# The order in which the row maxima of a causal softmax are taken

## The edit

The order of the twelve entries of `A_BLOCKS` is another. The set is the same, the half-0 entries still come before the half-1 entries, and entries 4 to 7 keep their places. Entries 0 to 3 had the widths 512, 384, 256, 128 and have 128, 256, 384, 512; so have entries 8 to 11.

```diff
 B_BLOCKS = [(c, j) for c in range(2) for j in range(4 * c + 4)]
-A_BLOCKS = [(3, 0), (2, 0), (1, 0), (0, 0), (4, 0), (5, 0), (6, 0), (7, 0), (7, 1), (6, 1), (5, 1), (4, 1)]
+A_BLOCKS = [(0, 0), (1, 0), (2, 0), (3, 0), (4, 0), (5, 0), (6, 0), (7, 0), (4, 1), (5, 1), (6, 1), (7, 1)]
```

## The program it belongs to

```python
q = q * cos + _rotate_half(q) * sin
k = k * cos + _rotate_half(k) * sin
att = jnp.einsum('bhtd,bhsd->bhts', q, k) * scale
att = jnp.where(causal, att, jnp.finfo(att.dtype).min)
att = jax.nn.softmax(att, axis=-1)
y = jnp.einsum('bhts,bhsd->bhtd', att, v)
```

## The kernel as it stood

| | before |
|---|---|
| time, median of 3 (us) | 676.28 |
| lowest to highest (us) | 669.39 to 679.84 |
| profiled execution's own time (us) | 664.29 |
| its span (us) | 662.5 |
| its mean granted TensorE clock | 0.953 |
| PE busy | 593.2 us, 90% |
| DVE busy | 486.6 us, 73% |
| ACT busy | 346.0 us, 52% |

### One profiled run, no edit

One profiled execution on the slowest core, in us unless ns is written; L12 is line 12 of the kernel. 1 busy time (PEld: TensorE's weight loads), 2 busy tenths in 40 slices (PEclk: granted clock), 3 DMA queues, 4 the chain that ended last, 5 costly groups with the idle time before them and its releaser, 6 DMA issues. The chain is left out here.

```text
span 662.5 us, 12384 instructions
## 1 busy us (share of the span) xinstructions
PE 593.2 (90%) x4284; PEld 415.7 (63%) x4284; DVE 486.6 (73%) x1503; ACT 346.0 (52%) x711; POOL 177.9 (27%) x340
## 2 busy tenths in 40 slices
PE   1986778989998977999999999998999997999997
PEld 0775666778887865654545454544454545888987
DVE  5589886687778767878787888779888422876764
ACT  3845336423224462567777767666777774223221
POOL 7673446320013544641414111113120000000000
PEclk9999879999989997569999999999999997999999
DMA  8000000043332200000000000000000002234332
GB/s 291 5 0 1 1 0 1 4 139 118 94 101 81 82 33 0 1 1 1 1 2 2 1 2 1 1 1 2 1 1 1 1 1 66 92 120 128 111 120 75
DMA packets 18669, 27.98 MB, mean 42 GB/s; under 512 B 2984, under 2 KB 7208, under 8 KB 18608
## 3 DMA queue, kind: packets, MB, share of 16 engines
q1 hardware_dynamic: 17888, 25.85, 12.3%
q10 hardware_dynamic: 720, 1.34, 0.7%
HBM read 25.85 MB, written 1.33 MB: 41 GB/s over the span
## 5 line engine op out<-in xcount | busy, mean ns | idle before, releaser
L825 ACT ACTIVATE arena<-bank 128x512 f32<-128x512 f32 (+3 forms) x384 | 166.2, 496 | 67.1 <-PE bank L1652 46.8
L1674 PE MATMUL bank<-kza,qta 64*128 64x512 f32 (+3 forms) x384 | 137.8, 442 | 7.7 <-DVE work L1198 3.5
L1195 DVE CUSTOM_DVE_ANT_0 bank<-bank,mask_qk 128x512 f32<-128x512 f32 (+3 forms) x256 | 119.2, 518 | 30.6 <-PE bank L1674 30.2
L1640 PE MATMUL bank<-qtb,kza 64*128 64x512 f32 (+3 forms) x384 | 132.0, 411 | 4.3 <-ACT arena L825 1.9
L1674 PEld LDWEIGHTS bank<-kza,qta 64*128 64x128 f32 x384 | 64.9, 198 | 81.3 <-DVE work L1195 43.8
L755 ACT ACTIVATE work<-bank 128x512 f32<-128x512 f32 x80 | 47.8, 598 | 113.4 <-PE bank L1318 113.2
L1198 DVE TENSOR_REDUCE work<-bank 128x1 f32<-128x512 f32 x128 | 80.2, 683 | 15.6 <-PE bank L1674 15.6
L1121 DVE TENSOR_TENSOR work<-work,bank 128x512 f32<-128x512 f32 x80 | 54.8, 684 | 47.7 <-PE bank L1318 43.0
L1528 PE MATMUL bank<-dw,work 128*128 128x128 f32 x640 | 85.7, 278 | 0.9 <-DVE work L1125 0.9
L1528 PEld LDWEIGHTS bank<-dw,work 128*128 128x128 f32 x640 | 82.0, 193 | 5.0 <-issue 1.1
L1640 PEld LDWEIGHTS bank<-qtb,kza 64*128 64x128 f32 x384 | 63.9, 187 | 28.7 <-ACT arena L825 17.1
(11 more groups left out here) (184 smaller groups left out, 1061.6 us busy)
## 6 DMA issues: line engine op xcount, KB each, us to landing
kt<-cw_rows SPq DMA_DIRECT2D x160, 128.0 KB, 2.9
x<-x_in SPq DMA_DIRECT2D x4, 256.0 KB, 7.8
y_out<-x SPq DMA_DIRECT2D x4, 256.0 KB, 3.3
arena<-gw_in SPq DMA_DIRECT2D x1, 640.0 KB, 9.8
arena<-uw_in SPq DMA_DIRECT2D x1, 640.0 KB, 8.6
dw<-dw_in SPq DMA_DIRECT2D x1, 640.0 KB, 9.5
work<-q_in SPq DMA_DIRECT2D x2, 256.0 KB, 8.3
arena<-const_in ACTq DMA_DIRECT2D x1, 400.0 KB, 7.3
```

Source lines behind the costliest of these rows:

```text
L825: act.activation(pb[:, blk % 2, h, 0:w], s_bank(n)[:, 0:w], ACT.Exp, scale=SCALE).then_inc(p_ready, 1)
L1195: ins = dve.tensor_tensor_reduce(out=src, in0=src, in1=mask_qk[:, CW - w:], scale=1.0, scalar=-3e38, op0=ALU.add, op1=ALU.max, accum_out=dst)
L1640: ins = pe.matmul(s_bank(n)[:, 0:w], kz(s, h, j // CT)[pair(h), j % CT * P:(j % CT + 1) * P], qtb[pair(h), s % 2, (c + 1) * CW - w:(c + 1) ...
L1674: pe.matmul(a_bank(n)[:, 0:w], qta[pair(h), slot(b, g), i * P:(i + 1) * P], kz(s, h, half)[pair(h), 0:w], start=True, stop=True).then_inc( ...
```

## On the chip

Change in run time: +2.2%.

| | before | after |
|---|---|---|
| time, median of 10 runs each (us) | 672.72 | 681.75 |
| lowest to highest (us) | 662.73 to 694.65 | 677.65 to 685.67 |
| ratio to before, 95% interval | | 1.0215 (1.0159 to 1.0270) |
| profiled execution's own time, its span (us) | 664.29, 662.5 | 671.64, 669.9 |
| its mean granted TensorE clock | 0.953 | 0.946 |

A forecast was written before the change was run, and what follows sets the result against it. It took the last narrow block of each group to be held up by VectorE's wide maxima and TensorE's wider pairs: +0.9 - 0.2 = +0.7 us a group, 14 groups, +10 us, likeliest 686 us, range 675 to 699.

The forecast's parts named there:

- Nothing is waiting to be won: Four narrow blocks of a group: 9.93 us with maxima, about 9.9 without, so maxima are already hidden, 2.5 us a block.
- Last block of each group as the place: Last narrow block of each group: four masked 512-wide maxima beside 128-wide exponentials cost VectorE and TensorE time, +0.9 us.
- where 0.2 was forecast: First block of each group: TensorE gains nothing, a lighter VectorE gives back perhaps 0.2 us.
- The four wide blocks stay as they are: Four wide blocks between the two narrow groups of a step: claimed unchanged.
- +0.7 us a group, 14 groups, 10 us: Overlapped causal steps: +0.9 - 0.2 us a group, two groups in each of seven steps, +10 us.
- The term of four times 180 ns, 0.7 us: TensorE, last block of each group: a pair costs its wider half, each 512-wide maximum 180 ns longer, 0.7 us for four.
- Two costs added: Last block of each group: TensorE's 0.7 us and VectorE's 2.9 us against its 2.5 us block, taken as +0.9 us.
- The other way: First two blocks of each group: if waits come from both engines being wide, 0.5 us gained, late maxima hidden, 669 us.

## Afterwards

### Why the prediction was right in direction and place, and wrong in how the sum is made up

The main cause: turning the order puts wide maxima late and 512-wide ones beside 128-wide exponentials at the end of each group of narrow blocks, where TensorE and VectorE both fall behind. At equal clock that costs 3.7 us. The other part, 4.2 us (± 1.3), is that TensorE's mean granted clock was 0.9243 over 18 runs of the new order against 0.9325 over 47 of the old; together they make the 7.9 us between the means. That the clock was lower is measured, why it was is argued only.

- **Forecast 686 us, 10 us more than a median of 676.28; 681.75 us came, 9.0 us above the 672.72 then measured for before.** The range of 675 to 699 us holds it, and so does the direction. That the size came near is luck: half of it comes from where the forecast looked, half from a thing that it left out. It gave 0.60 to a change within 2% and 0.35 to slower by over 2%; the ratio of 1.0215 (1.0159 to 1.0270) does not part the two, and over all ten runs each the means are 1.1% apart.
- **"Nothing is waiting to be won" in the narrow blocks: right for the first group, not read for the second.** The first took 9.93 us with narrow maxima beside them and about 9.9 without any. With the late maxima cut to 128 columns on both engines its marked stretch, from the copy of the result bank after block 0 to that after block 4, was back at 10.00 us, and not below the old 9.92. The second group took 10.96 us, which the forecast did not look at, and with those cuts the stretch that holds it fell to 21.02 us from 21.51 under the old order.
- **Last block of each group as the place: right for most of it.** The marked stretch went from 9.92 to 10.26 us. Blocks 0 and 1 together gave back 0.08 us (5.74 to 5.66 us), none of it in block 0, where 0.2 was forecast. TensorE's way from the fourth maximum of block 2 to the start of block 4 went from 2.73 to 3.15 us. Of these 0.42 us 0.26 go when the last block's matmuls are 128 wide; 0.15 stay even with both engines narrow there, as VectorE's reduction of a 384-wide maximum, which was 256 wide, frees its bank later.
- **"The four wide blocks stay as they are": wrong by a little.** In a step at full clock in both profiles they gained 0.19 us (12.19 to 12.00), while the first group lost 0.34 and the second 0.35.
- **+0.7 us a group, 14 groups, 10 us: this step failed, over twice too large.** The schedule cost 3.7 us, 0.26 a group with the wide blocks' gain in it. The term of four times 180 ns, 0.7 us, for wider pairs took every 512-wide maximum as paid in full: on TensorE's way the four cost 0.26 us.
- **Two costs added: wrong for the first group, open for the rest.** The forecast took 0.9 us for TensorE's 0.7 and for VectorE's excess over a 2.5 us block. By its own numbers these are 0.7 + 0.4; and back to back the late reductions start 0.65 us apart, so four of them fill 2.7 us and not 2.9. With only the late matmuls narrow the marked stretch stayed at 10.25 us, with only the late reductions narrow at 10.29, with both narrow it was 10.00: there the two are limits side by side, each enough for the loss. With the matmuls narrow the wait moved to the third maximum of block 4, which waited for VectorE's last late tile. In the stretch with the second group it was otherwise: narrow reductions alone brought 21.83 us down to 21.22, below the old 21.51. Over the kernel at equal clock, narrow reductions alone gave back all 3.7 us and narrow matmuls alone 2.4.
- **The other way, 669 us by 0.5 us won in each group: it did not come.** The first two blocks gained 0.08 us, and the late maxima did not hide.
- **The clock: missing from the forecast.** Both orders let it fall now and then in the causal stage. In one profile of the new order TensorE waited 0.82 us for VectorE's late reductions, was busy 1.62 and 1.56 of 2 us, and its clock then went from 2.4 to 1.2 GHz for some 10 us; the old order's profile had it busy throughout at that place, at 2.4 GHz. But a second profile of the new order has the same wait there, 1.21 busy us of 2, and kept 2.4 GHz, so a single wait does not settle it. Over many runs single edits moved the mean clock. Of two kernels with the same data on the same chip, the one with only the late matmuls narrow had 0.895 (4 runs, 692.3 us) and the one with only the late reductions narrow 0.944 (10 runs, 665.6 us). With both narrow it was 0.913 (4 runs, on another chip). So narrow matmuls went with a lower clock (0.944 to 0.913); that narrow reductions raise it (0.895 to 0.913) lies within the scatter of four runs each. The new order itself had 0.924, but the cut kernels also have the exponentials' scale 1000 times smaller, and what other data do to the clock was not tested. That the old order's better clock comes from a VectorE without backlog is argued from these pairs and not shown.

The Trainium skill, page "TensorE: Matmul & The Clock Gate", section "A second HAM failure mode: psum-queue depth-cycling", says that brief idle times of TensorE between groups of matmuls that rotate through PSUM banks can make its clock swing between its two levels. One trace agrees in kind, with a granted clock of 0.50 after a wait of 0.82 us for a bank and stretches of 1.6 busy us in 2; another has the same wait and kept its clock.

The Trainium skill, page "TensorEngine Tiling (Array Packing)", section "Key Properties", says that tiles of the array work independently and in parallel. The trace agrees: in the profile of before a 512-wide score (0.49 us) and the first of two 512-wide maxima (0.72 us for the two) both started at 367.03 us.

### What to carry to other kernels

When two streams of matmuls run beside each other and the widths of one are put in another order, do not price every wider tile in full: four of them, each 180 ns longer, cost 0.26 us together here, not 0.7. Look too at what the consumer has in hand when a bank is wanted again, and at the blocks that gain. When an engine and its consumer are both late, relieving only one may change nothing in one stretch (10.25 and 10.29 us against 10.26) and win everything back in another (21.22 us against 21.83), so read more than one stretch of a step.

Where the granted clock differs from run to run, set time against clock before reading a difference of a per cent: here 0.01 of mean clock was worth 5 us, more than the whole change of schedule (3.7 us).

### What the runs showed of the hardware that was not expected

A kernel with less work on TensorE was slower: with 384 of 512 columns taken from 56 matmuls of the overlapped steps and the eight of the leading step, the median went from 681.75 to 692.33 us, while at an equal clock of 0.93 that kernel would have been 2.4 us faster (676.8 against 679.2, an estimate by 5.1 us per 0.01 of clock). It also had a smaller scale in its exponentials; with that scale in both, taking the same columns from the matmuls went with a mean clock of 0.913 in place of 0.944, on two chips. And one program's mean granted clock, alone on its core, ran from 0.904 to 0.953 in 35 runs, from 692.0 to 663.7 us.
